# Epsilon and the gate difference on GpSimd, weight loads in halves, and a later second power: one change to a fused attention and feed-forward kernel

## The edit

1. VectorE no longer adds epsilon to a variance; GpSimd does, in an instruction of its own ahead of each power, with a semaphore between the two.
2. The difference of the two gate rows (`wgd`) is computed by GpSimd in slot 6, and no longer by VectorE in the gate of batch 0.
3. At the start GpSimd takes the power of batch 1 after both low halves of batch 0 and no longer before them.
4. The two weight loads of 1,024 KB are cut into halves of 512 KB. Behind the maxima rows of batch 1 goes the first half of w1, behind those of batch 2 the second half of w1, the biases and the first half of w2, behind those of batch 3 the second half of w2. ScalarE waits for the half that it reads.

```diff
         s_xv = [sem(f"s_xv{n}") for n in range(XV)]
-        s_w1, s_w2, s_small = sem("s_w1"), sem("s_w2"), sem("s_small")
+        s_w1, s_w2 = ([sem(f"{w}{n}") for n in range(2)] for w in ("s_w1", "s_w2"))
+        s_small = sem("s_small")
         s_stk = [sem(f"s_stk{n}") for n in range(4)]
...
         s_fill = [sem(f"s_fill{n}") for n in range(4)]
         s_hi, s_lo, s_q0, s_k0hi, s_k0lo = map(sem, ("s_hi", "s_lo", "s_q0", "s_k0hi", "s_k0lo"))
...
             sem, ("s_ods", "s_odT", "s_rden", "s_attT", "s_aT", "s_x1"))
         s_lead, s_mask, s_chosen, s_xb = map(sem, ("s_lead", "s_mask", "s_chosen", "s_xb"))
...
                     sp.dma_start(wgb[:, :, :].rearrange("p a c -> p (a c)"), wg.partition_broadcast(128)).then_inc(s_small, 16)
-                    sp.dma_start(w1t[:, :, :, :].rearrange("p a e f -> p (a e f)"), w1).then_inc(s_w1, 16)
+                if step < 2:
+                    half = slice(step * EXPERTS * HID, (step + 1) * EXPERTS * HID)
+                    sp.dma_start(w1t[:, step, :, :].rearrange("p e f -> p (e f)"), w1[:, half]).then_inc(s_w1[step], 16)
                 if step == 1:
-                    sp.dma_start(w2t[:, :, :].rearrange("p u l -> p (u l)"), w2).then_inc(s_w2, 16)
                     sp.dma_start(bias[:, :, :].rearrange("p e l -> p (e l)"), b2.partition_broadcast(128)).then_inc(s_bias, 16)
                     sp.dma_start(b1t[:, :], b1).then_inc(s_bias, 16)
+                if step:
+                    half = slice((step - 1) * HM * L, step * HM * L)
+                    sp.dma_start(w2t[:, (step - 1) * HM:step * HM, :].rearrange("p u l -> p (u l)"),
+                                 w2[:, half]).then_inc(s_w2[step - 1], 16)
...
                         max_row(b + 1, n)
-                if b < 2:
+                if b < 3:
                     load_weights(b)
...
         def _(pool):
-            def rstd(b, mv, count, s_var, s_rstd):
+            def rstd(b, mv, count, s_var, s_eps, s_rstd):
                 pool.wait_ge(s_var, count)
+                pool.tensor_scalar(mv[:, b % 2, 10:11], mv[:, b % 2, 9:10], EPS, None, ALU.add).then_inc(s_eps, 1)
+                pool.wait_ge(s_eps, count)
                 pool.tensor_tensor(mv[:, b % 2, 11:12], mv[:, b % 2, 10:11], power[:, 0:1], ALU.pow).then_inc(s_rstd, 1)
...
             pool.wait_ge(s_const, 1)
-            rstd(0, mv1, 1, s_var1, s_rstd1)
-            rstd(1, mv1, 2, s_var1, s_rstd1)
+            rstd(0, mv1, 1, s_var1, s_eps1, s_rstd1)
             pool.wait_ge(s_k0hi, 1)
...
             pool.tensor_tensor(parts[:, 0, 0, :], qk[:, 0, 0, :], parts[:, 0, 1, :], ALU.subtract).then_inc(s_lo, 1)
+            rstd(1, mv1, 2, s_var1, s_eps1, s_rstd1)
             low(1)
-            rstd(2, mv1, 3, s_var1, s_rstd1)
+            rstd(2, mv1, 3, s_var1, s_eps1, s_rstd1)
             pool.memset(identf[:, :], 0.0).then_inc(s_const, 1)
...
                 for c in prepared(n):
-                    rstd(c, mv1, c + 1, s_var1, s_rstd1)
+                    rstd(c, mv1, c + 1, s_var1, s_eps1, s_rstd1)
                 if j == 0 and b >= 5 and b % 2:
...
                 if j == 0 and b >= 2:
-                    rstd(b - 2, mv2, b - 1, s_var2, s_rstd2)
+                    rstd(b - 2, mv2, b - 1, s_var2, s_eps2, s_rstd2)
                 if j == 2 and b >= 2:
...
                     add_bias(b - 3)
+                if n == 6:
+                    pool.wait_ge(s_small, 32)
+                    pool.tensor_tensor(wgd[:, :], wgb[:, 0, :], wgb[:, 1, :], ALU.subtract).then_inc(s_wgd, 1)
...
                     pool.tensor_tensor(w2l[:, units, :], w2t[:, units, :], w2h[:, units, :], ALU.subtract).then_inc(s_w2l, 1)
-            rstd(B - 2, mv2, B - 1, s_var2, s_rstd2)
+            rstd(B - 2, mv2, B - 1, s_var2, s_eps2, s_rstd2)
             masks(B - 2)
...
             low_hidden(LAST - 1, 0)
-            rstd(B - 1, mv2, B, s_var2, s_rstd2)
+            rstd(B - 1, mv2, B, s_var2, s_eps2, s_rstd2)
             masks(B - 1)
...
         def _(dve):
-            def moments(b, src, mv, count, s_stat, s_aggr, s_var):
+            def moments(b, src, mv, count, s_stat, s_var):
                 m = mv[:, b % 2, :]
...
                 dve.wait_ge(s_stat, count)
-                dve.bn_aggr(m[:, 8:10], m[:, 0:6]).then_inc(s_aggr, 1)
-                dve.wait_ge(s_aggr, count)
-                dve.tensor_scalar_add(m[:, 10:11], m[:, 9:10], EPS).then_inc(s_var, 1)
+                dve.bn_aggr(m[:, 8:10], m[:, 0:6]).then_inc(s_var, 1)
...
                     dve.wait_ge(s_qk[place(c, QK)], 16 * turn(c, QK))
-                moments(c, qk[:, place(c, QK), 0, :], mv1, c + 1, s_stat1, s_aggr1, s_var1)
+                moments(c, qk[:, place(c, QK), 0, :], mv1, c + 1, s_stat1, s_var1)
...
                 dve.wait_ge(s_x1, b + 1)
-                moments(b, x1[:, b % X1, :], mv2, b + 1, s_stat2, s_aggr2, s_var2)
+                moments(b, x1[:, b % X1, :], mv2, b + 1, s_stat2, s_var2)
...
                 if b == 0:
-                    dve.tensor_tensor(wgd[:, :], wgb[:, 0, :], wgb[:, 1, :], ALU.subtract).then_inc(s_wgd, 1)
                     dve.wait_ge(s_wgd, 1)
...
                 if n in (8, 9):
-                    act.wait_ge(s_w1, 16)
                     half = n - 8
+                    act.wait_ge(s_w1[half], 16)
                     act.activation(w1h[:, half, :, :], w1t[:, half, :, :], ACT.Copy).then_inc(s_w1h, 1)
                 if n in (12, 13):
-                    act.wait_ge(s_w2, 16)
+                    act.wait_ge(s_w2[n - 12], 16)
                     half = slice((n - 12) * HM, (n - 11) * HM)
```

More of the change, by code:

```diff
@@ L132, in build @@
         s_fill = [sem(f"s_fill{n}") for n in range(4)]
-        s_stat1, s_aggr1, s_var1, s_rstd1, s_qn = map(sem, ("s_stat1", "s_aggr1", "s_var1", "s_rstd1", "s_qn"))
+        s_stat1, s_var1, s_eps1, s_rstd1, s_qn = map(sem, ("s_stat1", "s_var1", "s_eps1", "s_rstd1", "s_qn"))
         s_hi, s_lo, s_q0, s_k0hi, s_k0lo = map(sem, ("s_hi", "s_lo", "s_q0", "s_k0hi", "s_k0lo"))
@@ L138, in build @@
             sem, ("s_ods", "s_odT", "s_rden", "s_attT", "s_aT", "s_x1"))
-        s_stat2, s_aggr2, s_var2, s_rstd2, s_xn = map(sem, ("s_stat2", "s_aggr2", "s_var2", "s_rstd2", "s_xn"))
+        s_stat2, s_var2, s_eps2, s_rstd2, s_xn = map(sem, ("s_stat2", "s_var2", "s_eps2", "s_rstd2", "s_xn"))
         s_lead, s_mask, s_chosen, s_xb = map(sem, ("s_lead", "s_mask", "s_chosen", "s_xb"))
```

## The computation

```python
def attention(q, k, v, gamma):                 # q normed, k = v = ctx, 8 heads of 16
    qk = einsum('bhdq,bhdl->bhql', qh, kh) / sqrt(16)
    ret = einsum('bhql,bhdl->bhdq', softmax(qk), vh)
    return gamma * ret.reshape(B, 128, 256)

def ffn(x, ...):
    top = argmax(softmax(einsum('bsh,eh->bse', x, Wg)), axis=-1)
    out0 = gelu(x @ W0a.T + b0a) @ W0b.T + b0b
    out1 = relu(x @ W1a.T + b1a) @ W1b.T + b1b
    return where(top == 0, out0, out1)

x = x + attention(layernorm(x), ctx, ctx, gamma)
x = x + ffn(layernorm(x), ...)
```

## The kernel as it stood

| | before |
|---|---|
| median of 3 runs | 228.93 us (228.88 to 229.73) |
| the profiled execution: its time, its span | 228.8 us, 227.0 us |
| busy over the span: PE, DVE, ACT, POOL | 95%, 77%, 64%, 61% |
| busy between 0 and 20 us: PE, DVE, ACT, POOL | 17.12, 14.90, 6.27, 12.11 us |
| busy between 20 and 36 us (16 us) | 13.60, 13.50, 10.42, 5.18 us |
| busy between 36 and 56 us (20 us) | 17.40, 19.03, 15.96, 15.31 us |
| busy between 56 and 104 us (48 us) | 48.00, 40.04, 34.86, 35.98 us |
| busy between 104 and 190 us (86 us) | 85.73, 66.14, 64.19, 51.67 us |
| GB/s moved, the first eight fortieths of the span (5.675 us each) | 139, 222, 332, 197, 107, 353, 388, 226 |
| one power on POOL (L267), one low half of a batch on POOL (L272) | 595 ns, 1278 ns |
| epsilon on DVE (L378), 32 of them | 154 ns each |
| granted TensorE clock | 1.0 in all 40 slices |
| w1t and w2t loads, 1,024 KB each | 7.2 and 7.9 us to landing |

### One profiled run, no edit

How to read it: one execution, slowest core, us unless ns; L and a number is a source line. 1 busy time by engine, 2 the same in 40 slices (tenths; PEclk the granted TensorE clock), 3 DMA queues, 4 the chain that set the end, 5 groups by cost and what they waited for, 6 DMA issues and landing times.

```text
span 227.0 us, 5325 instructions
## 1 busy us (share of the span) xinstructions
PE 216.2 (95%) x2036; PEld 166.0 (73%) x2041; DVE 174.5 (77%) x357; ACT 146.3 (64%) x220; POOL 137.8 (61%) x180
## 2 busy tenths in 40 slices
PE   7889897888999999999999999999999999999995
PEld 2334454446786888788787978787878886989994
DVE  7499987999679976997699959996688734446683
ACT  6204766876985597857785769559755877745240
POOL 6752313979889717973689348961865187555720
PEclk9999999999999999999999999999999999999999
DMA  4695499644224350626052712423112000000101
GB/s 139 222 332 197 107 353 388 226 143 143 94 67 173 83 178 6 230 68 221 4 163 95 226 35 77 140 83 132 29 48 74 0 27 3 23 26 0 49 1 46
DMA packets 19393, 26.40 MB, mean 116 GB/s; under 512 B 1992, under 2 KB 12840, under 8 KB 19112
## 3 DMA queue, kind: packets, MB, share of 16 engines
q1 hardware_dynamic: 18942, 25.66, 34.4%
q10 hardware_dynamic: 426, 0.40, 0.5%
HBM read 11.01 MB, written 2.10 MB: 58 GB/s over the span
## 4 chain that ended last, share of the span: by engine, by line
PE 78%; DVE 9%; DMA 4%; ACT 4%; issue 3%; POOL 1%; SPq 0%
PE ff L782 21%; PE ff L802 13%; PE od L729 11%; PE st L717 11%; PE ff L814 7%; PE smax L704 5%; DVE nmax L396 4%; PE od L737 3%; ACT P L578 2%; DMA qkst<-mlow 2%; PE od L744 2%; PE tr L755 2%; PE od L686 2%; PE tr L765 2%; DMA qkst<-parts 1%
## 5 line engine op out<-in xcount | busy, mean ns | idle before, releaser
L578 ACT ACTIVATE P<-st 128x1024 f32<-128x1024 f32 x64 | 66.2, 1034 | 39.3 <-PE st L717 38.7
L396 DVE TENSOR_REDUCE nmax<-smax 128x4 f32<-128x1024 f32 x54 | 65.9, 1221 | 16.1 <-PE smax L704 15.1
L267 POOL TENSOR_TENSOR mv<-mv,power 128x1 f32<-128x1 f32 x32 | 19.0, 595 | 47.9 <-DVE mv L378 47.8
L782 PE MATMUL ff<-xnTh,w1h 128*128 128x256 f32 x128 | 38.7, 302 | 0.0
L782 PE MATMUL ff<-xnTh,w1l 128*128 128x256 f32 x128 | 36.0, 281 | 0.0
L782 PE MATMUL ff<-xnTl,w1h 128*128 128x256 f32 x128 | 35.8, 280 | 0.0
L285 POOL TENSOR_TENSOR hidL<-hid,hidH 128x1024 fp32r<-128x1024 f32 x13 | 31.0, 2386 | 6.7 <-DVE hidH L457 5.3
L717 PE MATMUL st<-qkst 64*128 64x256 f32 x256 | 32.2, 330 | 2.4 <-DMA qkst<-mlow 1.4
L611 ACT ACTIVATE hid<-ff,b1t 128x256 f32<-128x256 f32 x64 | 26.1, 479 | 10.8 <-PE ff L782 10.7
L802 PE MATMUL ff<-w2h,hidH 128*128 128x256 f32 x124 | 32.0, 291 | 0.0
L729 PE MATMUL od<-P,vt 128*32 128x256 f32 x512 | 30.9, 382 | 0.0
(11 more groups left out here) (81 smaller groups left out, 373.8 us busy)
## 6 DMA issues: line engine op xcount, KB each, us to landing
qkst<-parts SPq DMA_DIRECT2D x47, 256.0 KB
xv<-in_xv SPq DMA_DIRECT2D x16, 256.0 KB, 2.9
qk<-in_qk SPq DMA_DIRECT2D x15, 256.0 KB, 3.5
out<-y SPq DMA_DIRECT2D x16, 128.0 KB, 2.6
w1t<-in_w SPq DMA_DIRECT2D x1, 1024.0 KB, 7.2
w2t<-in_w SPq DMA_DIRECT2D x1, 1024.0 KB, 7.9
qkst<-parts ACTq DMA_DIRECT2D x1, 256.0 KB
qkst<-mlow SPq DMA_DIRECT2D x16, 8.0 KB
```

The costliest lines, as they stand in the source:

```text
L267: pool.tensor_tensor(mv[:, b % 2, 11:12], mv[:, b % 2, 10:11], power[:, 0:1], ALU.pow).then_inc(s_rstd, 1)
L396: dve.tensor_reduce(nmax[:, c % 2, :, :, j].rearrange("p a e -> p e a"), (ff if c in WIDE and j % 2 else smax)[:, :, :, :], AX.X, ALU.max, ...
L578: act.activation(P[:, b % 2, j, :, :, :].rearrange("p e a l -> p (e a l)"), st[:, :, :, :].rearrange("p e a l -> p (e a l)"), ACT.Exp, sca ...
L782: mm = pe.matmul(ff[:, u // 2 % 2, u % 2, :], w[:, a, e, m * 128:(m + 1) * 128], xs[:, i % 2, a, :], start=a == 0 and n == 0, stop=a == LC ...
```

## Forecast, written ahead of the run

TensorE was taken as the limit from 56 us on, so only earlier time could move: +0.9 (late start) - 1.36 (row wait) - 0.65 (VectorE relief) = -1.1 us, giving 227.8 us, range 226.9 to 229.2.

## Measured

Change in run time: -0.42%.

The changed kernel takes 228.01 us (median of 18 runs, 227.86 to 229.44) against 228.87 us for the kernel before (18 runs, 228.43 to 229.73): a ratio of 0.9958, 95% interval 0.9943 to 0.9972. It is faster by 0.4%, 0.86 us. The profiled execution spans 226.1 us against 227.0.

The account below looks back on a forecast made before the run.

Parts of the forecast that it names:

- The row wait: Batch 2's scores: with 512 KB fewer ahead, the maxima row lands about 1.4 us sooner and the whole 1.36 us wait goes.
- The late start: At the start: epsilon on GpSimd and batch 1's later power delay the first reduction to near 11.7 us, all behind 0.9 us late.
- What the later power was to bring: At the start: batch 0's low half, at 6.32 us before, moves up by some 0.1 us.
- The relief of VectorE: Between 36 and 56 us: VectorE loses the gate difference (0.33 us) and four epsilons (0.08 us each), about 0.65 us.
- The step that failed: From 56 us on TensorE is the limit, busy 48.00 of 48 and 85.73 of 86 us; time moves only before that.
- the slower case: 229.6 us: row still waits on the queue; start's 0.9 us and 0.4 us of GpSimd's longer rstd later outweigh VectorE's relief.

## Afterwards

### Why the prediction was right on the total and wrong in two of its parts

228.01 us were measured, 227.8 forecast, inside the range of 226.9 to 229.2. Faster by over 0.5% had the highest chance (0.47) and did not come; the measured 0.4% is a change within 0.5% (0.45). The direction and the main gain were right; two terms were wrong, in opposite directions, and that the total came so near is partly luck: a start 0.3 us less late than forecast hid more than half of a loss of 0.49 us that the sum had put at nothing. In the trace the terms are +0.60, -1.44, -0.58 and +0.49, which makes -0.93; forecast were +0.9, -1.36, -0.65 and 0. Work goes in slots, four to a batch, with one exponential of ScalarE in each; where times of two traces are compared below, it is by the starts of these exponentials, and the lead is how much earlier than in the kernel before they come.

- **Main cause.** The gain comes from the weight loads in halves. Alone they take the kernel from 228.90 to 227.44 us (ratio 0.9918, 0.9889 to 0.9946); the changed kernel with the loads whole takes 229.45 against 228.73 (1.0028, 1.0008 to 1.0048). So the change is -1.46 us of halves and +0.72 us of everything else, which adds to -0.74 where -0.86 was measured. The halves gain by ending a wait of TensorE for the low maxima row of batch 2.
- **The row wait, right.** I forecast that 512 KB less ahead of batch 2's low maxima row would take away the whole wait of 1.36 us. The scores behind it started 3.84 us after the row's issue instead of 5.31, and the exponentials went from 0.60 us late to 0.84 us early at that slot, a step of 1.44 us. With the halves alone, on a start that was not late, the same 3.84 us were found and the step was 1.43 us. The Trainium skill, on the page "DMA: Bandwidth & Descriptors", in "Queues, rings and completion order", says that each DMA engine takes the descriptors of a ring in order. The trace agrees as far as it goes: an 8 KB row took 5.3 us behind the whole load and at most 3.84 us behind the half.
- **The late start, right in kind, mis-sized.** I forecast that epsilon on GpSimd and batch 1's later power delay the first reduction of maxima, and all behind it, by 0.9 us. It was +0.60 at the first exponential. I had the first reduction near 11.7 us and it came at 11.61, 0.77 late. But the four reductions then ran 1.13 us apart instead of 1.18, the rate at which TensorE had fed them before, and caught up 0.15 us. With batch 1's power put back in its old place the kernel took 227.28 us and the first exponential came 0.08 us late instead of 0.60. With epsilon back on VectorE and the later power kept, it came 0.27 us late. So both share in it: before the change VectorE idled 0.69 us ahead of the first reduction, and the epsilons without the later power nearly fit into that (the reduction came 0.07 us late).
- **What the later power was to bring.** GpSimd takes batch 1's power later so that the low half of batch 0 can start sooner. I put that at 0.1 us sooner; it started 0.07 us later (6.39 us against 6.32). Freed of the second power, GpSimd started the keys' low half at 4.99 us, and VectorE's normalisation of batch 0 beside it took 0.81 us instead of 0.43. In the kernel before, batch 1's normalisation was the one that took 0.81 us, until 6.51 us, and ScalarE, its next user, was issuing a copy until 7.16 us, so nothing was lost by it.
- **The relief of VectorE, about right in sum.** For the epsilons and the gate difference taken off VectorE I forecast 0.65 us; 0.58 were found between the ninth exponential (36 us) and 63 us: 0.37 of it epsilon and 0.21 the gate difference, by the kernel with epsilon back on VectorE (227.65 us). I had them at 0.32 and 0.33: the gate starts only 0.16 us sooner behind the normalisation that it waits for (0.61 us after its start, not 0.77), not 0.33.
- **The step that failed: that the change can move time only before 56 us.** From there on I took TensorE as the limit and put GpSimd's longer work at nothing in the sum; I had 0.4 us for it in the slower case only. It cost 0.49 us in three steps, at 88, 112 and 137 us. Epsilon made GpSimd's run of power, copy, masks and bias adds 0.27 us longer there; the adds then lay under VectorE's normalisation, which took 0.55 us instead of 0.39; the cast and the low half behind it reached TensorE 0.15 us later. TensorE was already waiting 0.20 us for that low half before, so there was no slack. With the bias adds cut to half of the columns, and epsilon left where it was, the normalisation took 0.39 us, the lead stayed at 1.38 us to the end, and the kernel took 227.63 us.
- **The hold itself.** The traces show that VectorE's normalisation (one source, fp32, in SBUF) can be lengthened by a GpSimd operation that is running: 0.81 us beside the 0.73 us low half and 0.39 to 0.41 alone. Not every overlap is paid for. It took 0.41 to 0.43 us beside GpSimd's power on 128x1, and in the kernel before it began at 89.33 us under bias adds that ended at 89.47, and took 0.39 us. The Trainium skill, "SBUF — State Buffer", section "Who interferes with whom", states that VectorE in a mode with two ports and GpSimd share a pair of ports under an exclusive lock, and that the later one blocks until the first has finished. Where it was held, the traces agree: the normalisation that starts at 5.06 us ends 0.15 us after the low half, which ends at 5.72 us, and the one at 87.91 us ends 0.14 us after the adds do at 88.32. The run with short adds shows that the adds lengthen the normalisation. That they do it by the lock, and not by some other tie between the two engines, rests on that page alone, and no run shows in which mode the normalisation ran.

The slower case that I named was 229.6 us: the row still waits on the queue, the start's loss stands and GpSimd's longer work costs 0.4 us later on. The changed kernel with both weight loads whole again shows all three, the row's wait at 1.41 us, and took 229.45 us.

### What to carry to other kernels

On a queue that serves both bulk loads and small transfers that someone waits for, cut the bulk by what stands ahead of the small one, and check that the rest lands by its own deadline: here that was worth 1.4 us of 229, with no instruction of a compute engine added. Moving a small instruction to the less busy engine is not free because that engine is idle a third of the time: look at the chain it stands in (three powers in a row at the start) and at what its delay will lie under on the other engine. Test the parts of a bundle one by one: here the halves carried the whole net gain, the reordering cost 0.5 us beside the epsilons and brought nothing, and the epsilons on GpSimd took 0.33 us at the start and 0.49 us later for a relief of 0.37. The gate difference showed a gain of 0.21 us and no cost, but it was not run by itself.

### What the runs showed of the hardware

- A profile books the time that VectorE is held up beside GpSimd as busy time of the held instruction, not as a wait: in the changed kernel a normalisation of 128x256 read 0.39 us alone, 0.55 us where it met the end of the bias adds, 0.76 us at 41.86 us, where GpSimd's low half of a weight block ran until 42.47 us, and 0.81 us beside a low half of the keys. A changed duration of an unchanged instruction is the sign to look for.
- At the start of the kernel an epsilon on 128x1 took 0.22 us on GpSimd, and the power that waits for it started 0.30 us after the epsilon had started. On VectorE it took 0.15 us, and the next instruction, which does not wait for it, started about 0.08 us after it had started.
- Two traces can differ by 0.2 us at the start without a cause in the edit: with the halves alone, which change nothing before 25 us, the first reduction still came 0.20 us sooner.
